# Batch 2's first statistics and root placed before the scales' second peak; the last step's GpSimd addition placed after two roots

### Which function is being tuned?

```python
h = _layernorm(x) * (1 + ca) + sa
x = x + ga * attn(h, w_in, w_out)     # q, k, v, a, g projections; gated linear recurrence in chunks of 64
h = _layernorm(x) * (1 + cb) + sb
x = x + gb * ffn(h, w_gate_up, w_proj)
# ffn: wq = ternary_quant(w)  (per group of 64: mean |w| as scale)
#      gate, up = split(h @ wq_gu.T); y = rms_norm(silu(gate) * up) @ wq_p.T
```

### What was edited?

VectorE's `first_ln(2)`, with the waits for the inputs of batches 2 to 7, leaves the first feed-forward and goes before `scale_peak()`. GpSimd's `inverse_std_shift(2)` goes before `query_norm(1)`. TensorE's filler products before the first feed-forward (`keep_busy`) go from 3 to 2. In GpSimd's last step the residual addition of batch 5 (`second_residual(f - 1)`) goes behind the two roots of the last batch.

```diff
@@ gpsimd, step
                 query_norm(b)
                 if last:
-                    second_residual(f - 1)
-                if last:
                     for n in range(2):
                         inverse_std(1, b + n, slice(2 * n, 2 * n + 2))
+                    second_residual(f - 1)
                     hidden_rs(f)
@@ gpsimd
             inverse_std(1, 0)
+            inverse_std_shift(2)
             query_norm(1)
-            inverse_std_shift(2)
             hidden_rs(0)
@@ vector, ffn_tiles (LN_AT was 2)
-                    if first and m == LN_AT:
-                        first_ln(following)
                     if 1 <= m <= lows:
                         low(f, m - 1)
@@ vector
             key_value(1)
+            for b in range(2, B):
+                dve.wait_ge(x_in[b], 16)
+            first_ln(2)
             scale_peak()
             dve.wait_ge(t2_ps, 1)
...
                 memory_scan(1, h)
-            for b in range(2, B):
-                dve.wait_ge(x_in[b], 16)
             ffn_tiles(0, 1, 2, first=True)
@@ tensor
             query_sums(1)
             pe.wait_ge(wbf_ok, 12)
             pe.wait_ge(proj_read, NM + 8)
-            keep_busy(ring[2], WARM // 4)
+            keep_busy(ring[2], WARM // 6)
             for m in range(NH):
```

More of the change, by code:

```diff
@@ L257, in adaln_attention_ffn_kernel @@
         ADDS = ((0, 2), (1, 3), (0, 4), (1, 5), (0, 6), (1, 7), (0, 1))
-        LN_AT = 2
         MEAN_AT = (2, 3)
```

### What did one profiled run look like?

The page is one execution under the profiler, slowest core; times in us unless marked ns, Lnnn a source line. Parts: engine busy times, 40 slices in busy tenths (PEclk is TensorE's granted clock), DMA queues, the critical chain, the costliest instruction groups (busy, mean ns, idle before and its releaser), DMA issues.

```text
span 405.4 us, 6977 instructions
## 1 busy us (share of the span) xinstructions
PE 383.7 (95%) x2297; PEld 241.2 (59%) x2297; DVE 359.5 (89%) x748; ACT 286.2 (71%) x510; POOL 122.5 (30%) x192
## 2 busy tenths in 40 slices
PE   7888999986999999999999999999999999989895
PEld 6445646732747567555855585548645864548454
DVE  5799999897998799989998999989998998797886
ACT  3579884768394595969697977888687869650491
POOL 4041741080130333315240606070605140451301
PEclk9999999999999999999999999999999999999999
DMA  7993020000000000000010001000100010010101
GB/s 264 393 365 121 2 104 2 1 0 2 2 0 0 3 0 27 27 2 0 2 52 0 0 0 52 0 0 0 52 0 0 0 53 2 0 53 2 35 18 52
DMA packets 13589, 17.07 MB, mean 42 GB/s; under 512 B 488, under 2 KB 12288, under 8 KB 13312
## 3 DMA queue, kind: packets, MB, share of 16 engines
q1 hardware_dynamic: 13568, 16.80, 12.0%
HBM read 12.59 MB, written 4.21 MB: 41 GB/s over the span
## 4 chain that ended last, share of the span: by engine, by line
PE 72%; DVE 14%; issue 6%; ACT 5%; POOL 1%; DMA 1%; POOLq 0%; DVEq 0%; SPq 0%; ACTq 0%
PE ring L1311 22%; PE ring L1377 18%; PE rows L1404 12%; PE ring L1360 7%; PE turn L1291 3%; PE rows L1340 2%; PE ring L1384 2%; DVE wraw L929 1%; DVE hidden_all L936 1%; DVE recur L861 1%; PE turn L1350 1%; ACT xn L625 1%; PE turn L1399 1%; DMA x_all<-in_L_attn_x_dram 1%; DVE recur L879 1%
## 5 line engine op out<-in xcount | busy, mean ns | idle before, releaser
L1377 PE MATMUL ring<-ffn_in,wguT 128*128 128x512 f16 x512 | 114.0, 379 | 3.5 <-DVE wraw L929 2.4
L1377 PEld LDWEIGHTS ring<-ffn_in,wguT 128*128 128x128 bf16 x512 | 49.6, 99 | 63.5 <-ACT wraw L600 4.7
L1311 PE MATMUL ring<-h_hi,win_hi 128*128 128x512 f16 x160 | 60.6, 379 | 1.5 <-ACT hidden_all L490 1.5
L1311 PE MATMUL ring<-h_hi,win_lo 128*128 128x512 f16 x160 | 60.6, 379 | 0.0
L1311 PE MATMUL ring<-h_lo,win_hi 128*128 128x512 f16 x160 | 60.6, 379 | 0.0
L600 ACT ACTIVATE wraw<-ring,now_f 128x512 f32<-128x512 f32 x64 | 43.9, 686 | 23.1 <-PE ring L1377 22.6
L929 DVE SCALAR_TENSOR_TENSOR wraw<-ring,now_f,wraw 128x512 f32<-128x512 f32 x64 | 47.7, 746 | 9.8 <-PE ring L1377 5.7
L1404 PE MATMUL rows<-wprojT,hidden_all 128*128 128x256 bf16 x480 | 55.2, 273 | 0.9 <-DVE hidden_all L936 0.9
L1404 PEld LDWEIGHTS rows<-wprojT,hidden_all 128*128 128x128 f16 x480 | 46.8, 98 | 7.8 <-DVE hidden_all L936 1.7
L936 DVE TENSOR_TENSOR hidden_all<-wraw,hidden_all 128x512 f16<-128x512 f32 x64 | 47.3, 740 | 1.2 <-ACT hidden_all L606 1.0
L606 ACT ACTIVATE hidden_all<-wraw 128x512 f16<-128x512 f32 x64 | 39.8, 622 | 2.1 <-DVE wraw L929 2.0
(11 more groups left out here) (226 smaller groups left out, 716.0 us busy)
## 6 DMA issues: line engine op xcount, KB each, us to landing
x_all<-in_L_attn_x_dram SPq DMA_DIRECT2D x8, 512.0 KB, 10.1
out_dram<-x_all SPq DMA_DIRECT2D x7, 512.0 KB, 2.9
wraw<-in_L_ffn_w_gate_up_dram SPq DMA_DIRECT2D x1, 2048.0 KB, 13.2
gates<-gate_rows_dram SPq DMA_DIRECT2D x2, 1024.0 KB, 4.7
ffn_in<-in_L_wmod_dram SPq DMA_DIRECT2D x3, 512.0 KB, 7.6
wraw<-in_L_ffn_w_proj_dram SPq DMA_DIRECT2D x1, 1024.0 KB, 9.1
recur<-in_L_attn_w_in_dram SPq DMA_DIRECT2D x1, 768.0 KB, 5.5
recur<-in_L_attn_w_in_dram SPq DMA_DIRECT2D x2, 256.0 KB, 6.0
```

Of the source, the lines that this page charges most:

```text
L1311: mm = pe.matmul(ring[n % 4][:, :], w, r[:, h, :], start=(k == 0), stop=(k == 5))
L1377: mm = pe.matmul(ring[2 * ((m + 1) % 2) + which][:, :], wguT[:, h, at:at + P], r[:, h, :], start=(k == 0), stop=(k == 3))
```

### How long did it take before?

| what | value |
|---|---|
| time, median of 3 runs | 407.61 us (407.03 to 409.82) |
| time of the profiled execution | 407.14 us |
| its span in the profile | 405.4 us, granted TensorE clock 0.999 |
| PE busy | 383.7 us (95%) |
| DVE busy | 359.5 us (89%) |
| ACT busy | 286.2 us (71%) |
| POOL busy | 122.5 us (30%) |
| chain that ended last | PE 72%, DVE 14%, issue 6%, ACT 5%, POOL 1%, DMA 1% |
| L421, the residual addition on POOL | 7 times, mean 2360 ns |

### What was expected?

TensorE bounds most of the span, but in the first feed-forward the chain of waits runs through VectorE, GpSimd and ScalarE. Net 0.83 − 1.9 = −1.1 us, 1.0 kept: 406.6 us, range 405.5 to 407.9.

### Faster or slower?

New time over old: 0.9959, so close to no change.

| what | before | after |
|---|---|---|
| median of 20 runs each | 407.99 us (407.03 to 409.97) | 406.87 us (404.88 to 408.93) |
| ratio, 95% interval | | 0.9959 [0.9944, 0.9974] |
| profiled execution | 407.14 us, span 405.4 us | 406.76 us, span 405.0 us |
| granted TensorE clock in it, mean | 0.999 | 0.991 |

The kernel became faster by 1.1 us in the median.

What follows compares the result with a forecast made beforehand.

Steps and rivals of the forecast that it cites:

- Later first SiLU, 0.83 us: First feed-forward: moved batch 2 statistics cost VectorE 1.92 us, idle time absorbs 1.09, so the first SiLU starts 0.83 later.
- ScalarE regains 1.9 us, net −1.1, of which 1.0 is kept: First feed-forward, fourth step: without the 2.21 us wait for GpSimd's shift ScalarE regains about 1.9 us; net −1.1, 1.0 kept.
- The late addition "changes a tenth or two at most": Last step: GpSimd's 2.36 us addition fits 4.11 us of idle after the roots; changes a tenth or two at most.
- The way named for the other side: First feed-forward: 0.83 us stay, nothing returns, as ScalarE's fourth step waits for block means through TensorE: 408.4 us.

### Why was the prediction right in its number and only in part in its reasons?

The kernel took 406.87 us where 406.6 was predicted, a gain of 1.1 us where 1.0 was forecast. But two terms that the prediction left out, each of about 1 us, cancelled, and that they did is luck. **The main cause of the measured gain is the one called negligible: GpSimd's late addition no longer holds up a VectorE subtraction of the last step. Moved alone, it took the kernel from 407.06–407.19 us to 405.97–406.29 at full clock, and from 408.06 to 407.37 in the median. The early statistics cut about as much at full clock, but over all runs nothing of it was left, as TensorE's clock fell: alone they took 408.19 us against 408.06.** How the 1.1 us divide over all runs is less sure than at full clock: the interval of the late addition alone, 0.9962 to 1.0003, just reaches 1, and the two parts' medians, each alone, add up to 0.6 us.

*Later first SiLU, 0.83 us: mechanism right, size somewhat high.* The prediction charged the moved statistics with 1.92 us, of which idle time on VectorE absorbs 1.09. In a profile of the changed kernel at full clock (with the third filler back) the first SiLU started 0.64 us later than before (81.74 against 81.10). Up to the change the two traces are within 0.03 us of each other.

*ScalarE regains 1.9 us, net −1.1, of which 1.0 is kept: right at full clock.* The prediction let the fifth SiLU follow its gate product, once the wait for GpSimd's shift is gone. In the same profile that SiLU started at 91.09 us instead of 92.13, and the first Gram product at 100.27 instead of 101.28: 1.0 us earlier. Since the first SiLU was 0.64 us late, ScalarE regained 1.7 us. The one full-clock run of the kernel with the early statistics alone took 406.02 us, 1.1 us below the kernel before.

*The late addition "changes a tenth or two at most": this step failed.* It looked only at whether GpSimd has room for the 2.36 us at the new place, which it has: the next root still waited 1.79 us. It did not ask what the addition did to others at the old place. There VectorE's subtraction of two SBUF operands took 2.47 us where its 64 instances have a median of 0.69, ended 0.55 us after the addition, and TensorE's down products waited for it. With the addition late the longest subtraction took 0.81 us, and the last step ran 1.08 us quicker from GpSimd's seed addition to VectorE's first residual in the changed kernel. With the early statistics kept and the addition put back, the 2.47 us were there again. A different GpSimd instruction of 1.89 us at that place, with the real addition and its store left late, brought a subtraction of 1.99 us back: GpSimd's instruction itself is the cause, not the store. The Trainium skill, "SBUF — State Buffer", section "SBUF: two separate sides", says that VectorE and GpSimd share one port pair as an exclusive lock for a whole instruction, taken by a VectorE instruction with two SBUF inputs against a GpSimd one that reads SBUF. The traces agree: beside the addition and beside the other instruction the subtraction ended 0.55 us after GpSimd's recorded end, 0.13 us less than the 0.68 us that it takes alone. The trace before could have shown it: the subtraction's group has a mean of 740 ns, and a look at its minimum and maximum finds the one of 2469 ns.

*TensorE's clock: not in the sum.* The prediction took the full clock of the profile before for granted. The profile after shows 0.57 from 80 to 84 us and 0.60 from 100 to 104 us, and 16 Gram products in 3.21 us instead of 1.92. Such drops are not new: of 29 runs of the kernel before, nine had a mean clock of 0.999 and took 407.1 us, the others took up to 409.6. But they cost more with the early statistics. The mean of the 29 runs is 408.12 us, 1.0 above those at full clock; the mean of the 12 runs with the early statistics alone is 408.24, 2.2 above their single run at full clock. In the changed kernel full clock would give a gain of about 2.1 us (404.88 and 405.10 against 407.06 to 407.19), and its median keeps 1.1.

*Why the drops are dearer with the early statistics: shown in part.* The early statistics open a gap of 0.85 us on TensorE, where the broadcast waits for the later peak. Three filler products in that gap brought all six runs to 405.25–405.74 us (ratio 0.9941 [0.992, 0.9963]), while three or five fillers at the old place left the spread (404.9 to 411.0 and 404.9 to 409.6). So in these runs the place of the fillers matters more than their number. Yet the drop at 80 us stayed with the gap filled, a drop near 80 us also stands in the trace of the late addition alone, where the statistics are at their old place, and six runs on one chip are few. Nor does the gap bring a drop each time: the profile with three fillers at the old place has the gap of 0.85 us and, like the changed kernel, a wait of 1.67 us before the Gram products, and both stretches at full clock. Why a drop comes in one run and not in the next stays open.

*The way named for the other side* (0.83 us stay, nothing returns, because the block means come late) did not come about: TensorE's product for the block means did wait 0.89 us for ScalarE, as in the kernel before, but the SiLU after it still started 1.0 us earlier.

### What carries over to other kernels?

When a GpSimd instruction moves, ask what it overlaps at either place: here GpSimd instructions of 2.37 and 1.89 us held a VectorE subtraction of two SBUF operands until they ended (2.47 and 1.99 us instead of 0.68), and the maximum (not the mean) of a group of equal instructions shows it. When a wait is moved ahead of a stage, look at the gap it opens on TensorE, and compare runs at full clock before adding up path lengths: here the time fell by 2.1 us at full clock and by 1.1 us in the median. A forecast that hits is no proof of its terms; undoing the parts one at a time tests them.

### What did the runs show of the hardware?

- VectorE instructions with one operand in PSUM ran through beside the same kind of addition: in the kernel before, the product at 380.62 took 0.75 us while an addition of 2.36 us ran from 380.63; the median of that group is the same. The subtraction, which reads both operands from SBUF, is the one that stretched.
- Short GpSimd instructions (0.67 to 0.81 us) cost the subtraction little: where they had started first, it took 0.78 to 0.80 us instead of 0.68. It is the same hold, only smaller: four such subtractions in the last step of the kernel before, from 350.08 to 356.00 us, ended 0.54 to 0.56 us after GpSimd, as the long one did.
- It holds the other way round too. Where the subtraction had started first (357.36), it took its 0.68 us, and the GpSimd product that followed 0.04 us later took 0.81 us; beside an instruction with an operand in PSUM (354.73) the same product took 0.32. The kernel before:

```profile
353.45 0.81 POOL L407 TENSOR_TENSOR nt_b<-nt_a,q_nms 128x64 f32<-128x64 f32 x1
...
354.01 0.80 DVE L936 TENSOR_TENSOR hidden_all<-wraw,hidden_all 128x512 f16<-128x512 f32 x1
...
354.73 0.74 DVE L929 SCALAR_TENSOR_TENSOR wraw<-ring,now_f,wraw 128x512 f32<-128x512 f32 x1
...
355.04 0.32 POOL L411 TENSOR_TENSOR q_rs<-q_rs,nt_a 128x64 f32<-128x64 f32 x1
...
357.36 0.68 DVE L936 TENSOR_TENSOR hidden_all<-wraw,hidden_all 128x512 f16<-128x512 f32 x1
357.40 0.81 POOL L411 TENSOR_TENSOR q_rs<-q_rs,nt_a 128x64 f32<-128x64 f32 x1
```

- The same program on the same chip took 407.06 to 409.63 us at mean clocks of 0.999 to 0.986, so the mean clock belongs beside every time when effects of 0.3% are compared. It sets the runs at full clock apart (407.06 to 407.19 us at 0.999), but does not order the others: those at 0.992 took 407.87 to 409.58 us.
